# A graph network's edge passes: look-ups ahead of the preceding step's sums, and attention's small tiles in PSUM

### Which function is being tuned?

```python
# L0: relational convolution, two rounds; segments are (node, type)
agg = segment_sum(x[src], dst * r + edge_type)          # mean per (node, type), then W_r
# L1: cosine
sim = dot(Wh[row], Wh[col]) / max(|Wh[row]| * |Wh[col]|, EPS)
prop = segment_sum(base * relu(+-sim) * Wh[col], row)
# L2: attention
edge_e = exp(leaky_relu(s_src[src] + s_dst[dst]))
h_prime = segment_sum(edge_e * h[dst], src) / segment_sum(edge_e, src)
# L3: two plain propagations
h1 = segment_sum(norm * x[row], col);  h2 = segment_sum(norm * h1[row], col)
```

### Which lines change?

In the three passes with look-ups TensorE does the look-ups of step s+1 between the transposes of s+1 and the sums of s. The look-ups wait for the first weighing operation of step s (which reads the looked-up values), where they waited for the last one. In attention the looked-up values of 8 tiles lie in one PSUM bank where they lay in two, the exponentials go to a PSUM tile of their own, and the numbers 0..127 that masks are compared with are copied to PSUM, as the other passes have them.

```diff
-            found = ps("found", [P, 2, 512])
+            halves = 1 if ow == 1 else 2
+            found = ps("found", [P, halves, 512])
...
-        if kind == "attention":
-            numbers = c["iota"][:, :]
-        else:
-            held = ps("held", [P, 512])
-            numbers, weights = held[:, 0:P], [held[:, P:P + G]]
-            if kind == "typed_again":
-                weights = [ps(f"weights{s}", [P, 512])[:, 0:G] for s in range(2)]
+        held = ps("held", [P, 512])
+        numbers, weights = held[:, 0:P], [held[:, P:P + G]]
+        if kind == "typed_again":
+            weights = [ps(f"weights{s}", [P, 512])[:, 0:G] for s in range(2)]
...
-                        nc.scalar.activation(found[:, :, G:G + G // 2], small[:, 1, :].rearrange("p (h j) -> p h j", h=2), ACT.Exp).then_inc(expd, 1)
+                        nc.scalar.activation(weights[0], small[:, 1, :], ACT.Exp).then_inc(expd, 1)
...
-                    wait_positive(pe, weighed, s.g * KW)
+                    wait_positive(pe, weighed, (s.g - 1) * KW + 1)
+                    each = G // halves
                     for j in range(G):
-                        mm = pe.matmul(found[:, j // 4, (j % 4) * ow:(j % 4) * ow + ow], mask_t[:, j, :],
-                                       own[:, bass.ds(offsets[j], ow)], start=(j % 4 == 0), stop=(j % 4 == 3),
+                        mm = pe.matmul(found[:, j // each, (j % each) * ow:(j % each) * ow + ow], mask_t[:, j, :],
+                                       own[:, bass.ds(offsets[j], ow)], start=(j % each == 0), stop=(j % each == each - 1),
                                        skip_group_check=True)
...
                 def step(s):
                     if looks and not s.last(1, NG):
                         transposes(s.next())
+                        look_up(s.next())
                     sum_up(s)
-                    if looks and not s.last(1, NG):
-                        look_up(s.next())
...
                 def weigh_attention(s):
                     dve.wait_ge(expd, s.g + 1)
-                    dve.tensor_tensor(msg[s.slot][:, :, :].rearrange("p (h j) w -> p h j w", h=2),
-                                      rows[s.slot][:, :, 0:aw].rearrange("p (h j) w -> p h j w", h=2),
-                                      found[:, :, G:G + G // 2].unsqueeze(3).broadcast_to([P, 2, G // 2, aw]), ALU.mult).then_inc(weighed, 1)
+                    dve.tensor_tensor(msg[s.slot][:, :, :], rows[s.slot][:, :, 0:aw],
+                                      weights[0].unsqueeze(2).broadcast_to([P, G, aw]), ALU.mult).then_inc(weighed, 1)
```

More of the change, by code:

```diff
@@ L267, in _ @@
             def _(act):
-                if kind != "attention":
-                    nc.scalar.copy(numbers, c["iota"][:, :]).then_inc(numbered, 1)
+                nc.scalar.copy(numbers, c["iota"][:, :]).then_inc(numbered, 1)
                 if beside is not None:
@@ L446, in weigh @@
                         arrived(s)
-                        dve.tensor_tensor(small[:, 0, :].rearrange("p (h j) -> p h j", h=2), found[:, :, 0:G // 2],
-                                          r[:, :, D + 1].rearrange("p (h j) -> p h j", h=2), ALU.add).then_inc(weighed, 1)
+                        dve.tensor_tensor(small[:, 0, :], found[:, 0, 0:G], r[:, :, D + 1], ALU.add).then_inc(weighed, 1)
                         chain(s, 1)
@@ L482, in _ @@
                 dve.wait_ge(cleared, 2)
-                if kind != "attention":
-                    dve.wait_ge(numbered, 1)
+                dve.wait_ge(numbered, 1)
                 make_masks(Step(0, 0, 0))
```

### What does the profiler show before the change?

How to read it: one execution, slowest core, us unless ns; L and a number is a source line. 1 busy time by engine, 2 the same in 40 slices (tenths; PEclk the granted TensorE clock), 3 DMA queues, 4 the chain that set the end, 5 groups by cost and what they waited for, 6 DMA issues and landing times. The chain is left out here.

```text
span 18038.5 us, 186705 instructions
## 1 busy us (share of the span) xinstructions
PE 9880.0 (55%) x47025; PEld 8908.2 (49%) x47573; DVE 6313.0 (35%) x8580; ACT 2092.7 (12%) x4600; POOL 12402.6 (69%) x12590
## 2 busy tenths in 40 slices
PE   0484106888878333334777776888843333333333
PEld 0233005888843333334777776888843333333333
DVE  6999204444420222224444443222231111211111
ACT  0360000111146000001111111111100000000000
POOL 0487776777767777773666665777757777677775
PEclk9795555555579555555555555555555555555555
DMA  1480001111168111112111121111131111211111
GB/s 46 175 303 2 2 2 19 26 26 26 26 207 298 31 26 26 26 26 43 25 25 25 25 24 27 26 26 26 26 27 27 27 27 27 32 27 27 27 27 28
DMA packets 788010, 854.94 MB, mean 47 GB/s; under 512 B 329788, under 2 KB 617212, under 8 KB 787708
## 3 DMA queue, kind: packets, MB, share of 16 engines
q0 software_dynamic: 392288, 368.31, 12.6%
q1 hardware_dynamic: 395676, 486.09, 8.3%
HBM read 395.97 MB, written 457.57 MB: 47 GB/s over the span
## 5 line engine op out<-in xcount | busy, mean ns | idle before, releaser
L256 POOL DMA_INDIRECT prop_rows<-node_table,prop_index x3520 | 3358.7, 954 | 1290.1 <-issue 1123.9
L256 POOL DMA_INDIRECT typed_rows<-typed_table,typed_index x3520 | 3358.8, 954 | 1203.5 <-issue 1121.9
L357 PE MATMUL prop_sums<-prop_rows,prop_mask 128*128 128x64 f32 x7040 | 1545.5, 414 | 1572.8 <-issue 1410.6
L256 POOL DMA_INDIRECT cosine_rows<-node_table,cosine_index x1760 | 1679.4, 954 | 977.1 <-issue 497.5
L256 POOL DMA_INDIRECT attention_rows<-node_table,attention_index x1760 | 1776.3, 1009 | 692.2 <-issue 552.9
L357 PE MATMUL typed_sums<-typed_msg,typed_mask 128*128 128x64 f32 x7040 | 1526.4, 410 | 1009.7 <-issue 701.4
L1236 POOL DMA_INDIRECT order_b<-move_b_what,move_b_at x1664 | 1617.8, 972 | 667.0 <-issue 506.5
L384 DVE TENSOR_TENSOR prop_mask<-rec_a,prop_held 128x1024 f32<-128x1024 f32 x440 | 537.1, 1221 | 3646.9 <-PE prop_sums L357 3646.8
L357 PEld LDWEIGHTS prop_sums<-prop_rows,prop_mask 128*128 128x128 f32 x7040 | 1582.5, 330 | 13.1
L357 PEld LDWEIGHTS typed_sums<-typed_msg,typed_mask 128*128 128x128 f32 x7040 | 1563.9, 327 | 12.8
L348 PEld LDWEIGHTS prop_sums<-prop_zeros 128*128 128x128 bf16 x440 | 45.8, 104 | 2996.3 <-issue 2996.3
(11 more groups left out here) (309 smaller groups left out, 16893.1 us busy)
## 6 DMA issues: line engine op xcount, KB each, us to landing
typed_table<-y_buf SPq DMA_DIRECT2D x442, 448.0 KB, 3.2
typed_table<-spare SPq DMA_DIRECT2D x440, 448.0 KB
typed_rows<-typed_table,typed_index POOLq DMA_INDIRECT x3520, 2.4
prop_rows<-node_table,prop_index POOLq DMA_INDIRECT x3520, 2.5
cosine_rows<-node_table,cosine_index POOLq DMA_INDIRECT x1760
attention_rows<-node_table,attention_index POOLq DMA_INDIRECT x1760, 2.5
order_b<-move_b_what,move_b_at POOLq DMA_INDIRECT x1664, 2.1
node_table<-tab SPq DMA_DIRECT2D x8, 1666.0 KB, 18.5
```

The source lines that it names most:

```text
L256: pool.indirect_dma_start(rows[s.slot][:, j, :], None, table, bass.IndirectOffsetOnAxis(ap=index[s.slot][:, j:j + 1], axis=0),).then_inc(g ...
L357: mm = pe.matmul(sums[s.slot][:, bass.ds(regions[j], aw)], mask[s.slot][:, j, :], what, start=False, stop=(j == G - 1), skip_group_check=True)
```

### How long did it take before?

| | before |
|---|---|
| median of 3 runs | 18029.24 us (18026.53 to 18029.74) |
| profiled execution: own time / span | 18040.32 us / 18038.5 us |
| mean granted TensorE clock | 0.549 |
| TensorE matmul (PE) busy | 9880.0 us, 55% |
| weight load (PEld) busy | 8908.2 us, 49% |
| VectorE (DVE) busy | 6313.0 us, 35% |
| ScalarE (ACT) busy | 2092.7 us, 12% |
| GpSimd (POOL) busy | 12402.6 us, 69% |
| mean granted clock, 3500 to 4500 us (typed0) | 0.50 to 0.51 |
| the same, 9000 to 10000 us (cosine), 11000 to 13000 us (attention) | 0.51, 0.50 |

### Faster or slower?

Run time went up by 4.7%.

| | before | after |
|---|---|---|
| median | 18028.17 us (4 runs) | 18872.24 us (4 runs, 18871.33 to 18875.76) |
| ratio to before | | 1.0469, 95% interval 1.045 to 1.0487 |
| profiled span | 18038.5 us | 18874.0 us |
| PE / POOL busy | 9880.0 / 12402.6 us | 10152.1 / 12313.8 us |
| granted clock, whole run | 0.549 | 0.544 |

A forecast was written before the change was run, and what follows sets the result against it. The prediction took a ring closed by two mask buffers to bound the three passes with look-ups: +506 us typed0, +154 cosine, +253 attention, about 910, taken as 880, giving 18,910 us, range 18,740 to 19,020.

The forecast's parts named there:

- eight gathers fill a typed0 step: In typed0 before the change, eight gathers were said to fill each step, at a pace of 10.15 us.
- the ring sums, look-ups, weighing: In cosine before the change, this cycle was said to close each step, at 11.10 us; the change breaks it.
- the new ring: Passes with look-ups: two mask buffers chain sums, mask, transposes, copies and look-ups; 12.45 us in typed0, 11.8 in cosine and attention.
- the copies had run beside the sums: Before the change, ScalarE's copies of the transposes were said to run beside the sums; now they stand ahead of them.
- The terms of the sum: Losses over 220 steps: typed0 +2.30 a step (+506 us), cosine +0.70 (+154), attention +1.15 (+253); together about 910 us.
- look-ups and sums together: Typed0 step: look-ups 3.6 us, and 4.71 us from the sums' first weight load to the next mask, kinds included.
- Transposes and copies: Typed0 step: transposes and both copies of the turned mask were put at 2.74 us.
- the two handovers: Typed0 step: two handovers in the new ring, estimated at some 0.2 us together.
- The 30 us: Whole forecast: the loss was taken as 880 us where the sum gave about 910, since handovers overlap a little.
- attention's gathers might get shorter: Attention: the numbers in PSUM may shorten its gathers; no size given.
- they would no longer end the step: Attention after the change: its gathers no longer end the step, so shortening them was given no gain.
- The other side: Higher TensorE clock or earlier turned mask: gathers bind all three passes at about 10.1 us, 17,690 us; faster had chance 0.06.

### Why was the prediction right, and where its sizes were off?

The prediction was 18,910 us with a range of 18,740 to 19,020; the kernel takes 18,872.

*The main cause.* The kernel got slower because TensorE now does the look-ups of step s+1 ahead of the sums of step s, while masks have two buffers only. The mask of s+2 takes the buffer of the mask of s and waits for the sums of s; those stand behind the look-ups of s+1, these behind ScalarE's copies of the turned mask of s+1, these behind the transposes, and these behind that mask, which itself had waited for the sums of s-1. Before, look-ups ran beside the making of the next mask, and in typed0 and cosine the copies lay in the time in which TensorE waited for the messages; now mask, transposes, copies, look-ups and sums form a single ring, in which TensorE stands idle for 2.15 us until the mask is made and for 0.84 us until it is copied (one typed0 step). Typed0 went from 10.15 to 12.35 us a step, cosine from 11.10 to 11.74, attention from 10.65 to 11.67; over 220 steps each these make 849 us, where 844 were measured. With a third mask (and the loop unrolled for it) in the same order the kernel took 17,755 us, 1117 less; the same third mask and loop with the look-ups behind the sums again took 18,004. With two masks and the order of before put back, and attention's tiles left in PSUM, it took 18,017 us. With one more copy of 0.59 us ahead of the second, each step of the three passes became 0.62 us longer.

*What binds each pass before.* The prediction said that eight gathers fill a typed0 step and that the ring sums, look-ups, weighing closes a cosine step. Both held. A gather takes 0.95 us and the next follows 0.30 us later, so eight need some 10 us, and typed0 stayed at 10.13 to 10.15 us in the old order and in the new one with a third mask. In the old order a third mask left cosine at 11.05 us; in the new order with a third mask it fell to 10.23 us. Breaking the old ring was a real gain, which the new ring hid.

*What ran side by side before.* The prediction said that the copies had run beside the sums. The trace shows otherwise: in the typed0 step before, the second copy ended at 4418.50 us and the sums began at 4418.86, as soon as the messages were there. What the change took away is that TensorE looked up while the next mask was made, and that the copies lay in a time in which it waited for the messages anyway. The forecast did not suffer, since it added up the stages of the new ring and not the overlaps that were lost.

*The terms of the sum.* The new ring was the right one; every pass was put a little too high. Typed0 was given 12.45 us a step and took 12.35, cosine 11.8 against 11.74, attention 11.8 against 11.67, so the 910 us of the sum (880 as taken) were 844. In one typed0 step of the trace, look-ups and sums together, up to the next mask, take 3.26 + 4.95 = 8.21 us, where 3.6 + 4.71 = 8.31 was put down: the sums' first weight load starts while the last look-ups still run. Transposes and copies take 2.60 us and not 2.74, as TensorE is free when the mask arrives; the two handovers take 0.13 + 0.21 = 0.34 us and not 0.2. These errors partly cancel, to 12.36 us against 12.45. The 30 us were taken off since handovers overlap a little; the handovers proved longer, and it was the other two terms that were shorter, so this correction went the right way by luck.

*What was said of attention's tiles in PSUM.* That attention's gathers might get shorter, and that they would no longer end the step: both so. The mean gather went from 1009 to 955 ns, and in the changed kernel GpSimd waits 381.7 us in all for attention's messages (10.0 before). With the tiles in PSUM and the old order attention's pace fell by 0.06 us a step and the kernel took 18,017 beside 18,031 us, a difference within the noise (interval of the ratio 0.9983 to 1.0003). In the old order, too, the gathers did not end attention's step alone: a ring of 10.60 us through copies, exponentials and messages stood right behind them, as the trace of that kernel shows.

*The other side.* The forecast priced a way out at 17,690 us, for the case that the gathers bind all three passes, because TensorE's clock rises or because the turned mask comes earlier. The clock did not open it: in the changed kernel it stayed at 0.50 of full speed, the lower of its two levels (1.2 GHz), in stretches of all three passes (4000 to 4900, 9200 to 10400, 11800 to 12900 us). A mask that comes early did open it, with a third buffer: 17,755 us, at 10.13 to 10.23 us a step, and at a granted clock of 0.51 in the same stretches.

### What carries over to other kernels?

When an engine's work is moved ahead of other work of the same engine, follow the buffers round: who frees the buffer that the moved work's input is written to? If the freeing now stands behind the moved work, the pipeline has closed to a ring, and its length is the sum of all stages in it, also of those on engines that are hardly busy, as ScalarE was here at 11%. Here the tile to buffer once more was the mask alone (with typed0's kinds); the transposed mask and the looked-up values stayed single. The same order was 4.7% slower than before with two masks and 1.5% faster with three.

A quick test of whether a short operation lies on the ring is to do it twice: 0.62 us more of copying came back as 0.62 us a step.

### What did the runs show of the hardware?

A gather that GpSimd issued while VectorE made attention's mask took longer when both inputs of that comparison lay in SBUF. In the timeline of the kernel before:

```profile
11803.53 1.23 DVE L384 TENSOR_TENSOR attention_mask<-rec_b,iota 128x1024 f32<-128x1024 f32 x1 [4.24 <-PE attention_sums L357]
11804.11 1.48 POOL L256 DMA_INDIRECT attention_rows<-node_table,attention_index  x1 [0.30 <-issue]
```

The gather issued during the mask took 1.48 us, the others of that step 0.95 to 0.96. With the order of before and the numbers in PSUM:

```profile
11800.20 1.22 DVE L382 TENSOR_TENSOR attention_mask<-rec_b,attention_held 128x1024 f32<-128x1024 f32 x1 [4.24 <-PE attention_sums L355]
11800.53 0.96 POOL L254 DMA_INDIRECT attention_rows<-node_table,attention_index  x1 [0.30 <-issue]
```

The mean falls from 1009 to 955 ns; the mask takes as long as before (1.22 us). In the kernel before, too, the cosine pass compared with numbers in PSUM, and the gather issued during its mask (9202.68 us) took 0.95 us. The Trainium skill, in "SBUF — State Buffer", section "Who interferes with whom", says that a VectorE instruction with two SBUF inputs contends with a GpSimd instruction that reads SBUF, and that one with at most one SBUF input, outside the two-port modes, does not. This case's traces agree, for a gather whose index tile lies in SBUF: 1.48 against 0.95 us. Which of the gather's accesses waited, no run shows. Taking the stretch away brought attention 0.06 us a step, since another ring of about the same length held the step.
